# States of 64 columns in a two-layer RWKV kernel: column groups, row groups, and an earlier receptance mix

### What does this kernel compute?

```python
xa = _ln(x, ln1_w, ln1_b)
...
w = exp(-exp(time_decay + tanh(xw @ td_w1) @ td_w2)).reshape(b, l, h, s_)
r = (xr @ Wr.T).reshape(b, l, h, s_)
k = (xk @ Wk.T).reshape(b, l, h, s_)
v = (xv @ Wv.T).reshape(b, l, h, s_)
g = silu(xg @ Wg.T)

def step(s, rkvw):
    r_t, k_t, v_t, w_t = rkvw
    a = k_t[..., :, None] * v_t[..., None, :]
    out = einsum('bhi,bhij->bhj', r_t, u * a + s)
    s = a + w_t[..., :, None] * s
    return (s, out)
...
og = group_norm(out) * gn_w + gn_b        # per head
x1 = x + og * g @ Wo.T
xc = _ln(x1, ln2_w, ln2_b)
...
return x1 + sigmoid(xr2 @ Wfr.T) * (square(relu(xk2 @ Wfk.T)) @ Wfv.T)
```

### Which lines change?

A chunk's state has 128 x 128 places of which eight 16 x 16 diagonal blocks are used. The change keeps them in 64 columns: channel rows 0 to 63 pair with one half of the value columns and rows 64 to 127 with the other, for the two halves of the chunks crosswise. State products become two matmuls of 64 columns in two column groups; carry and applications two matmuls of 64 rows, each into a PO bank of its own; OE is added by two matmuls of 64 columns. Masks and STATE have 64 columns for each chunk. The centring of the group norm is split into two instructions that put the channels back in order, and VectorE's receptance mix of the feed-forward part (`V_FR`) comes ahead of level 0 instead of between levels 1 and 2.

```diff
-        STATE = sb("STATE", [P, C, P])
+        STATE = sb("STATE", [P, C, HW])
...
             def state_products(n, turns):
+                pe.sem_inc(s["states_begun"], 1)
                 for j in range(C // 2):
-                    for t in turns:
...
-                        last = nc.tensor.matmul(KV_BANKS[t][:, j * P:(j + 1) * P], kt_rows(ORDER.index(i), c)[lo:lo + wide, :],
-                                                VT[lo:lo + wide, c, :], start=True, stop=True)
+                    for r in range(2):
+                        for t in turns:
...
+                            keys = kt_rows(ORDER.index(i), c)[lo:lo + wide, r * HW:(r + 1) * HW]
+                            values = VT[lo:lo + wide, c, (r ^ h) * HW:(r ^ h) * HW + HW]
+                            last = nc.tensor.matmul(KV_BANKS[t][r * HW:(r + 1) * HW, j * HW:(j + 1) * HW], keys, values, start=True, stop=True)
...
             def apply(n, turns):
                 pe.wait_ge(s["kv_masked"], n * NTURN + turns[-1] + 1)
+                pe.sem_inc(s["states_begun"], 1)
...
-                        last = nc.tensor.matmul(PO[lo:lo + wide, c * P:(c + 1) * P], RB[i % 4][:, c * T + lo:c * T + lo + wide],
-                                                STATE_BUFFERS[ST_OF[t]][:, j, :], start=False, stop=False, skip_group_check=True)
+                            last = nc.tensor.matmul(PO[lo:lo + wide, r * BANK + c * HW:r * BANK + (c + 1) * HW], RB[i % 4][rows, c * T + lo:c * T + lo + wide],
+                                                    STATE_BUFFERS[ST_OF[t]][rows, j, :], start=False, stop=False, skip_group_check=True)
...
                 for c in range(C):
-                    last = nc.tensor.matmul(PO[:, c * P:(c + 1) * P], RB[LEVELS % 4][:, c * T:(c + 1) * T], STATE[:, c, :],
-                                            start=(c % (C // 2) == 0), stop=False, skip_group_check=True)
+                    for r in range(2):
+                        rows = slice(r * HW, (r + 1) * HW)
+                        last = nc.tensor.matmul(PO[:, r * BANK + c * HW:r * BANK + (c + 1) * HW], RB[LEVELS % 4][rows, c * T:(c + 1) * T], STATE[rows, c, :],
+                                                start=(c == 0), stop=False, skip_group_check=True)
...
                 for c in range(C):
-                    last = nc.tensor.matmul(PO[:, c * P:(c + 1) * P], OE[:, c * T:(c + 1) * T], IDENT,
-                                            start=False, stop=True, skip_group_check=True)
+                    for r in range(2):
+                        half = r ^ (c // (C // 2))
+                        last = nc.tensor.matmul(PO[:, r * BANK + c * HW:r * BANK + (c + 1) * HW], OE[:, c * T:(c + 1) * T],
+                                                IDENT[:, half * HW:(half + 1) * HW], start=False, stop=True, skip_group_check=True)
...
-                    nc.vector.tensor_tensor(masked, KV_BANKS[t].rearrange("p (c j) -> p c j", c=C // 2), hmask[h], ALU.mult).then_inc(s["kv_masked"], 1)
+                    nc.vector.tensor_tensor(masked, KV_BANKS[t][:, 0:C // 2 * HW].rearrange("p (c j) -> p c j", c=C // 2), hmask, ALU.mult).then_inc(s["kv_masked"], 1)
...
-                nc.vector.tensor_tensor(flat(XM).rearrange("p (h j) -> p h j", j=HS), wkv, GMEAN[:, :].unsqueeze(2).broadcast_to(heads),
-                                        ALU.subtract).then_inc(s["gcentred"], 1)
+                for r in range(2):
...
+                    last = nc.vector.tensor_tensor(centred, PO[:, r * BANK:(r + 1) * BANK].rearrange("p (c h j) -> p c h j", c=C, j=HS),
+                                                   mean.unsqueeze(3).broadcast_to([P, C, HW // HS, HS]), ALU.subtract)
...
                 if nxt:
-                    scale_level(m, 0)
-                    scale_level(m, 1)
-                    first_pairs(m, ln, 0, 2)
                     dve.wait_ge(s["v_ready"], m + 1)
                 toward(XC, MX[1], l, V_FR, s["fr_in"])
                 if nxt:
-                    first_pairs(m, ln, 2, 3)
+                    scale_level(m, 0)
+                    first_pairs(m, ln, 0, 1)
+                    scale_level(m, 1)
+                    first_pairs(m, ln, 1, 3)
```

More of the change, by code:

```diff
@@ L14 @@
 T = 128
+HW = P // 2
 NT = S // T
@@ L30 @@
 ORDER = [PAIR_LEVELS, LEVELS, 5, 6]
-VEC_FIRST, VEC_LAYER, VEC_TILE = 57, 12, 74
+VEC_FIRST, VEC_LAYER, VEC_TILE = 57, 12, 75
 XT = B * E
@@ L63, in build @@
         VEC = sb("VEC", [P, NL, NV, G])
[L66 to L69, removed]
+        CONST = sb("CONST", [P, 2 * P + HW + 3])
+        IDENT, HEAD = (CONST[:, i * P:(i + 1) * P] for i in range(2))
+        HALF_HEAD = CONST[:, 2 * P:2 * P + HW]
+        LMASK, EPS, ZERO = (CONST[:, 2 * P + HW + i:2 * P + HW + i + 1] for i in range(3))
         HEADU = sb("HEADU", [P, G, P])
@@ L166, in build @@
         PR += [flat(XM)[:, h * BANK:(h + 1) * BANK] for h in range(2)]
-        STATE_BUFFERS = [ST[t][:, :, :] for t in range(NST)]
-        STATE_BUFFERS += [b[:, :].rearrange("p (c j) -> p c j", j=P) for b in (PR[0], PR[1], PR[2], QB)]
+        STATE_BUFFERS = [ST[t][:, :, :].rearrange("p c j -> p (c j)") for t in range(NST)] + [b[:, :] for b in (PR[0], PR[1], PR[2], QB)]
+        STATE_BUFFERS = [b[:, 0:C // 2 * HW].rearrange("p (c j) -> p c j", j=HW) for b in STATE_BUFFERS]
         ST_OF = [t if t < QUADS else (t - QUADS) % NST for t in range(NTURN)]
@@ L196, in build @@
             k_copied v_copied r_copied g_done decay_done
-            scaled halves_copied product_ready sums_begun pairs_summed pairs_used part_ready pairs_joined
+            scaled halves_copied product_ready sums_begun states_begun pairs_summed pairs_used part_ready pairs_joined
             vt_ready vt_copied kt_ready kt_copied kv_ready_0 kv_ready_1 kv_ready_2 kv_ready_3 kv_masked carry_used applied_0 applied_1 applied_2 applied_3 state_done
@@ L434, in take_kt @@
                         if before:
-                            act.wait_ge(kv_ready[r], n * KV_TILE[r] + before)
+                            act.wait_ge(kv_ready[r], 2 * (n * KV_TILE[r] + before))
                 for h in range(2):
@@ L704, in state_products @@
             def state_products(n, turns):
+                pe.sem_inc(s["states_begun"], 1)
                 for j in range(C // 2):
-                    for t in turns:
-                        i, q, h = TURNS[t]
-                        lo, wide = (0, P) if i == LEVELS else (2 * (1 << i) * q, max(1 << i, DM))
-                        c = h * (C // 2) + j
-                        last = nc.tensor.matmul(KV_BANKS[t][:, j * P:(j + 1) * P], kt_rows(ORDER.index(i), c)[lo:lo + wide, :],
-                                                VT[lo:lo + wide, c, :], start=True, stop=True)
-                        if j == C // 2 - 1:
-                            last.then_inc(kv_ready[GROUP[t]], 1)
+                    for r in range(2):
+                        for t in turns:
+                            i, q, h = TURNS[t]
+                            lo, wide = (0, P) if i == LEVELS else (2 * (1 << i) * q, max(1 << i, DM))
+                            c = h * (C // 2) + j
+                            keys = kt_rows(ORDER.index(i), c)[lo:lo + wide, r * HW:(r + 1) * HW]
+                            values = VT[lo:lo + wide, c, (r ^ h) * HW:(r ^ h) * HW + HW]
+                            last = nc.tensor.matmul(KV_BANKS[t][r * HW:(r + 1) * HW, j * HW:(j + 1) * HW], keys, values, start=True, stop=True)
+                            if j == C // 2 - 1:
+                                last.then_inc(kv_ready[GROUP[t]], 1)
@@ L716, in apply @@
             def apply(n, turns):
                 pe.wait_ge(s["kv_masked"], n * NTURN + turns[-1] + 1)
+                pe.sem_inc(s["states_begun"], 1)
                 for j in range(C // 2):
[L720 to L725, removed]
-                        last = nc.tensor.matmul(PO[lo:lo + wide, c * P:(c + 1) * P], RB[i % 4][:, c * T + lo:c * T + lo + wide],
-                                                STATE_BUFFERS[ST_OF[t]][:, j, :], start=False, stop=False, skip_group_check=True)
-                        if j == C // 2 - 1:
-                            last.then_inc(applied[GROUP[t]], 1)
+                    for r in range(2):
+                        rows = slice(r * HW, (r + 1) * HW)
+                        for t in turns:
+                            i, q, h = TURNS[t]
+                            c = h * (C // 2) + j
+                            w = 1 << i
+                            lo, wide = (2 * w * q, 2 * w) if w < DM else (2 * w * q + w, w)
+                            last = nc.tensor.matmul(PO[lo:lo + wide, r * BANK + c * HW:r * BANK + (c + 1) * HW], RB[i % 4][rows, c * T + lo:c * T + lo + wide],
+                                                    STATE_BUFFERS[ST_OF[t]][rows, j, :], start=False, stop=False, skip_group_check=True)
+                            if j == C // 2 - 1:
+                                last.then_inc(applied[GROUP[t]], 1)
```

(63 more changed lines are left out.)

### What did one profiled run look like?

How to read it: one execution, slowest core, us unless ns; L and a number is a source line. 1 busy time by engine, 2 the same in 40 slices (tenths; PEclk the granted TensorE clock), 3 DMA queues, 4 the chain that set the end, 5 groups by cost and what they waited for, 6 DMA issues and landing times.

```text
span 909.2 us, 15508 instructions
## 1 busy us (share of the span) xinstructions
PE 866.3 (95%) x6064; PEld 608.8 (67%) x6064; DVE 685.1 (75%) x1170; ACT 314.2 (35%) x507; POOL 297.0 (33%) x195
## 2 busy tenths in 40 slices
PE   5998999999999999999999999999999999989988
PEld 4674787648774687747876487746877478754754
DVE  4449967888679867798778886798677985788562
ACT  2153223532442314433235324423144423343132
POOL 0436022732236222541227312352225412273000
PEclk9699999999999999999999999999999999999999
DMA  9400000000000003300010300000000000000000
GB/s 336 187 1 0 3 1 1 1 1 0 0 0 0 1 1 96 136 1 2 1 46 31 110 3 1 1 1 23 0 0 0 0 25 2 1 0 24 3 0 24
DMA packets 5077, 24.15 MB, mean 27 GB/s; under 512 B 608, under 2 KB 1248, under 8 KB 2848
## 3 DMA queue, kind: packets, MB, share of 16 engines
q1 hardware_dynamic: 5024, 23.41, 7.2%
HBM read 21.31 MB, written 2.10 MB: 26 GB/s over the span
## 4 chain that ended last, share of the span: by engine, by line
PE 75%; DVE 7%; issue 4%; POOL 2%; ACT 2%; DVEq 0%; POOLq 0%; ACTq 0%
PE PT L566 13%; PE PO L575 7%; PE EX L711 6%; PE EX L699 6%; PE PO L584 5%; PE PM L566 5%; PE PO L726 5%; PE PT L676 4%; PE PM L575 4%; PE PO L566 2%; POOL PR L300 2%; PE PO L840 2%; PE EX L649 2%; PE PM L634 2%; PE PO L797 2%
## 5 line engine op out<-in xcount | busy, mean ns | idle before, releaser
L274 POOL TENSOR_TENSOR MX<-MX,XA 128x1024 f32<-128x1024 f32 x32 | 72.0, 2270 | 267.9 <-DVE MX L1049 267.9
L306 POOL TENSOR_TENSOR PR<-RB,KB 128x512 f32<-128x512 f32 x80 | 102.8, 1303 | 57.9 <-DVE KB L1057 41.1
L699 PE MATMUL EX<-PR,CONST 64*64 64x512 f32 (+1 forms) x352 | 57.4, 574 | 14.0 <-issue 7.1
L1086 DVE TENSOR_TENSOR RB<-RB,WT 128x512 f32<-128x512 f32 x56 | 45.5, 813 | 31.0 <-ACT KB L420 19.4
L300 POOL TENSOR_TENSOR PR<-RB,KB 128x512 f32<-128x512 f32 x16 | 27.0, 1708 | 106.7 <-ACT RB L395 106.7
L566 PE MATMUL PT<-MX,Wg 128*128 128x256 f32 x256 | 60.9, 386 | 0.1
L566 PE MATMUL PT<-MX,Wk 128*128 128x256 f32 x256 | 60.0, 393 | 0.0
L419 ACT ACTIVATE RB<-RB 128x512 f32<-128x512 f32 x56 | 36.3, 648 | 64.7 <-DVE KB L1057 59.2
L566 PE MATMUL PT<-XC,Wv 128*128 128x256 f32 x256 | 58.6, 381 | 0.0
L575 PE MATMUL PO<-Wo,XM 128*128 128x512 f32 x128 | 57.1, 599 | 0.0
L306 POOL TENSOR_TENSOR XM<-RB,KB 128x512 f32<-128x512 f32 x40 | 51.1, 1294 | 16.8 <-PE EX L699 16.8
(11 more groups left out here) (195 smaller groups left out, 1824.1 us busy)
## 6 DMA issues: line engine op xcount, KB each, us to landing
Wk<-squares SPq DMA_DIRECT2D x2, 1024.0 KB, 7.6
Wv<-squares SPq DMA_DIRECT2D x2, 1024.0 KB, 7.2
Wr<-squares SPq DMA_DIRECT2D x2, 1024.0 KB, 8.1
Wg<-squares SPq DMA_DIRECT2D x2, 1024.0 KB, 9.2
Wo<-squares SPq DMA_DIRECT2D x2, 1024.0 KB, 11.3
Wfk<-squares SPq DMA_DIRECT2D x2, 1024.0 KB, 12.3
Wfr<-squares SPq DMA_DIRECT2D x2, 1024.0 KB, 13.6
Wfv<-squares SPq DMA_DIRECT2D x2, 1024.0 KB, 14.7
```

What stands on the lines that cost most here:

```text
L274: nc.gpsimd.tensor_tensor(mx[:, :, :, :], mx[:, :, :, :], XA[:, :, :, 1:T + 1], ALU.add).then_inc(s["mixed"], 1)
L306: nc.gpsimd.tensor_tensor(o[:, :].rearrange("p (k t s) -> p k t s", t=h, s=h), r.unsqueeze(3).broadcast_to(shape), k.unsqueeze(2).broadcas ...
L699: last = nc.tensor.matmul(EX[h][to:to + 64, j * BT:j * BT + wide], heads, PR[BUFFER[PAIRS[p][h]]][rows, lo_col:lo_col + wide], start=True, ...
L1086: last = nc.vector.tensor_tensor(halves(RB[(i + 1) % 4][:, :], h)[1], halves(RB[i % 4][:, :], h)[1], wl.unsqueeze(2).broadcast_to([P, nk, ...
```

### How fast was the old version?

| | before |
|---|---|
| median of three runs | 912.91 us |
| profiled execution, its own time | 911.02 us |
| span of the profile | 909.2 us |
| TensorE busy (matmuls) | 866.3 us, 95%, 6064 records |
| weight loads | 608.8 us, 67% |
| VectorE busy | 685.1 us, 75%, 1170 instructions |
| ScalarE busy | 314.2 us, 35% |
| GpSimd busy | 297.0 us, 33% |
| mean granted TensorE clock | 0.989 |

### Did it help?

Run time went up by 1.4%.

| | before | after |
|---|---|---|
| median | 912.89 us (911.63 to 913.1, four runs) | 934.64 us (920.4 to 939.73, four runs) |
| ratio | 1 | 1.0135, 95% interval 1.0087 to 1.0183 |
| span of the profiled execution | 909.2 us | 937.9 us (its own time 939.73 us) |
| TensorE records | 6064 | 8240 |
| VectorE busy | 685.1 us | 639.5 us |

The change made the kernel slower. The mean clock is lower than before in all four runs (0.959, 0.943, 0.936, 0.934, in the order of their times; the kernel before had 0.983 to 0.989 in all 34 runs beside the experiments), and this study is about why.

What follows compares the result with a forecast made beforehand. The prediction took TensorE, busy 95% of the span, to bound the kernel. It summed 2.6 us from the state stage and 0.8 us from the receptance mix over 8 tiles to 27 us saved: 886 us, range 868 to 900.

Steps and rivals of the forecast that it cites:

- TensorE is the bound: Whole kernel: TensorE is busy 95% of the span; in the state stage it alternates with VectorE, whose work releases it.
- Products and applications that run alone or in two groups lose about half: State stage: products of levels 5, 6 and 7 and applications of levels 5 and 6 save some 4 us per tile.
- With four groups side by side already, little: State stage: where four groups already run side by side, little gain was expected, because the count of matmuls doubles.
- OE's sum: Identity matmuls ending the state stage: twice as many weight loads may no longer hide, charged 1.5 us per tile.
- the carry gains nothing: Carry matmuls of the state stage: weights keep 128 columns with twice as many loads, so no gain was counted.
- VectorE's masks halve: State stage: two masks go from 1.28 to 0.76 us; with carry updates some 4.5 us of VectorE per tile.
- The state stage ends 2.6 us sooner: End of each tile's state stage: savings on TensorE and VectorE overlap, leaving 2.6 us per tile after OE's charge.
- The receptance mix, moved forward: VectorE's mix ahead of level 0: 4.07 to 1.67 us, saving VectorE 2.4 us, counted as 0.8 us per tile.
- The way to slower that was named: Weight loads and issue of 1,088 more matmuls set the pace, mask savings fall idle: 918 us; chance of slower 0.06.

### Why was the prediction wrong?

The main cause of the slower time is TensorE's clock. In the changed kernel TensorE runs in stretches at 1.2 GHz instead of 2.4 GHz after several state stages; in the profiled execution that costs 42 us over six tiles, where the change itself saves 2.5 us per tile. What opens the way to it is idle time of 0.6 and 0.9 us in each state stage, which the shorter products and masks uncovered. With matmuls whose results are not used put into these two openings the changed kernel took 902.1 us at a mean clock of 0.979 to 0.989, where it had taken 934.6 us at 0.934 to 0.959; with TensorE's loop over two tiles written out as well it took 895.1 us. The same number of such matmuls put a few microseconds behind the openings, with the loop written out, left it at 908.3 us and 0.963 to 0.989. In windows of 2 us these traces show a granted clock of 0.50 or 1.00, and values between only where it changes. The Trainium skill ("TensorE: Matmul & The Clock Gate", The HAM clock gate) describes a clock gate whose default is the throttled state and which activity releases, with 1.2 and 2.4 GHz as its two levels; the trace agrees with the two levels.

Point by point:

- **TensorE is the bound.** Right: it is busy 95% of the span before and after. But "bound" was read as "less work gives less time", and that was the step that failed: the sum priced every term at full clock and had no term for the clock. The shortened stage was forecast to turn idle time into gain; it turned some of it into openings, in a kernel that already had three fillers (matmuls whose results are not used) per state stage. In the kernel before with only the receptance mix moved, taking these three out cost 15 us (904.6 to 919.9), which shows what they are for.
- **Code size.** Also missing. The 1,088 more matmuls were thought of only as weight loads and issue. They make TensorE's loop so long that its code is loaded again in the second round (6 instruction packets in 86 us, none in 100 us before), and TensorE stood 1.7 us and 3.4 us in the two second rounds. With the loop alone written out the changed kernel had neither stop in the trace and took 912.7 us.
- **Products and applications that run alone or in two groups lose about half, some 4 us per tile.** Right in the sum, though each lost a little less than half: at full clock the products of level 7 went from 2.05 to 1.17 us, the applications of level 6 from 1.96 to 1.20 us; all groups of these levels together lost 4.3 us. With four groups side by side already, little: 1.08 us before for 32 records of applications, 0.86 us for 64 after.
- **OE's sum (the matmuls through the identity at the end of the state stage) pays for its weights, the carry gains nothing.** Right: 3.79 us instead of 2.05, a charge of 1.7 us where 1.5 was forecast; the carry 2.00 instead of 2.05 us. After, a matmul record of OE stands every 0.116 us (32 of them start within the 3.7 us from 454.45 to 458.17) though its 64 columns are half as many as before, and its weights still have 128. The Trainium skill ("TensorE: Matmul & The Clock Gate", LDWEIGHTS) says that the time of a load goes by the columns of the weights and gives their number divided by 1.2 in ns, which for 128 is an estimate of 0.107 us; the spacing of the records comes near it, while a single load stands in the trace with 0.19 us or more.
- **VectorE's masks halve.** About right: two take 0.76 us instead of 1.28, as forecast.
- **The state stage ends 2.6 us sooner.** Too much: in tile 4 from the first product to the end of OE's sum it takes 28.75 us at full clock (429.49 to 458.24) against 30.16 before (412.73 to 442.89), 1.4 us. The chain from the mixes over VectorE's scaling and GpSimd's addition (2.2 us each) to the hidden layer kept its length and now comes last, and TensorE stands 0.65 and 0.99 us for it, which it did not before.
- **The receptance mix, moved forward, saves 0.8 us per tile.** About right in size: with this part alone the kernel took 904.6 us, 1.1 us less per tile. The cause was partly wrong: its four instructions went from 4.07 to 3.71 us, not to 1.67, and the gain is that TensorE's openings in the pair stage fell from 1.8 to 0.7 us per tile.
- **The way to slower that was named,** weight loads and issue at 918 us, was not the one taken: at full clock a tile is 2.5 us shorter than before. That 918 us lies near the fastest measured run (920.4 us) is chance.

At full clock and without stops the time would have been 912.9 - 8 x 2.5 = 893 us, an estimate from the tile periods, beside 895.1 us measured with the openings filled and the loop written out; the forecast of 886 us was thus too low by some 0.9 us per tile, and the 42 us between 893 us and the median of 934.6 us came from the two things it left out.

What stays open: how much the matmuls of 64 columns add to the openings' effect. With openings among products and applications of 128 columns the clock was 0.963 to 0.974; with openings among those of 64 columns (loop written out) 0.949 to 0.975. The openings differ in place and size, so the two cannot be set against each other. Nor do the runs tell why the clock falls in one tile and not in the next with the same openings (the kernel with the loop written out had mean clocks of 0.949 to 0.975 in ten executions), or why openings of 0.9 to 1.1 us in the pair stages of the kernel before leave it at 1.00, while in tile 3 of the changed kernel a single one of 0.65 us in the state stage stands right ahead of half clock.

### What carries over to other kernels?

Before making a stage of a TensorE-bound kernel shorter, list what TensorE will wait for once it is: an opening of half a microsecond to one microsecond, harmless by its length, can bring a stretch at half clock; those of 14 to 24 us made their tile 6 to 10 us longer here. Not every opening does it. Put matmuls whose results are not used into such openings along with the change, exactly there, and compare tile periods at full clock with tile periods at reduced clock before judging the change itself. When small matmuls multiply inside a loop, compare the instruction packets of the second round with those of before; if they appear where there were none, look for stops of TensorE there, and write the loop out or keep its body shorter.

### What did the runs show of the hardware that was not expected?

Half clock lasts long after its cause: in the changed kernel the stretch that began near 228.2 us, 2.6 us after an opening of 0.9 us had ended, went on for some 17 us, through OE's sum and then matmuls of 256 columns. TensorE was busy for all of it. The next such stretch, in tile 3, lasted 24 us. The windows of that part of the changed kernel (the clock is the third number from the end):

```profile
220.00:240.00 20.00, 18.49 (x203) 15.35 (x204) 7.98 (x18) 0.28 (x1) 6.66 (x3) 0.70 0.00 1
240.00:260.00 20.00, 20.00 (x89) 15.06 (x90) 11.22 (x17) 10.73 (x15) 2.69 (x2) 0.87 0.00 1
```

0.70 of 20 us is 12 us at half clock, 0.87 is 5 us. Matmuls of 64 columns on 64 rows and 32 output columns each, in eight parts of the array, follow each other closely: 64 records of applications took 0.86 us, 13 ns each.
